# Transposes of the probabilities one by one between the matmuls of scores and values, in two layers of attention

## The diff under test

TensorE issues transpose i of the probabilities behind matmul i of the scores for the first half (four of six), and behind the value matmuls for the second half (four of six). If a slot has no scores or no values, the four come in a row. The waits of the transposes come along: for the probabilities ahead of the first, for pT_lo of the slot before ahead of each half. The scores still report as soon as their last matmul is issued, and the values too. ScalarE copies the first half ahead of the auxiliary evacuations and the second half behind the exponential. VectorE subtracts the first half ahead of the auxiliary reads and the second half behind the reciprocal.

```diff
--- before.py
+++ after.py
@@ -437,6 +437,13 @@
                         act.wait_ge(qk_bias_in, 16 * 2)
                     nc.scalar.activation(k_hi[j][:, cols], row, ACT.Identity, bias=bias).then_inc(aux_hi, 1)
 
+            def round_keys(m, half):
+
+                g, q = m // PER, m % PER
+                act.wait_ge(pT_ready[half], m + 1)
+                nc.scalar.activation(pT_hi[g % 2][:, PER * half:PER * (half + 1), P * q:P * (q + 1)],
+                                     pT[half][:], ACT.Copy).then_inc(pT_hi_ready[half], 1)
+
             for use, u in uses(-1, 0):
                 evacuate(use, u)
             for n in range(END):
@@ -448,8 +455,6 @@
                         act.wait_ge(x0_ready, g + 1)
                     act.wait_ge(y_ready, g + 1)
                     nc.scalar.activation(r_hi[s][:, cols], sums(g), ACT.Copy).then_inc(y_hi_ready, 1)
-                for use, u in uses(n, 0):
-                    evacuate(use, u)
                 g = group_at.get(n - 1, FIRST_GROUPS)
                 if g < FIRST_GROUPS:
                     s, cols = span(g)
@@ -460,10 +465,9 @@
                     g, q = m // PER, m % PER
                     if g >= 2 and q == 0:
                         act.wait_ge(y_ready, g - 1)
-                    for half in range(2):
-                        act.wait_ge(pT_ready[half], m + 1)
-                        nc.scalar.activation(pT_hi[g % 2][:, PER * half:PER * (half + 1), P * q:P * (q + 1)],
-                                             pT[half][:], ACT.Copy).then_inc(pT_hi_ready[half], 1)
+                    round_keys(m, 0)
+                for use, u in uses(n, 0):
+                    evacuate(use, u)
                 if n < SLOTS:
                     if n >= PBUFS:
                         act.wait_ge(pT_ready[1], n - PBUFS + 1)
@@ -471,6 +475,8 @@
                     nc.scalar.activation(probs[n % PBUFS][:], scores[n % 2][:], ACT.Exp,
                                          bias=neg_max[:, n:n + 1], accum_out=row_sum[:, n:n + 1]
                                          ).then_inc(exp_ready, 1)
+                if 0 <= m < SLOTS:
+                    round_keys(m, 1)
                 if n in values_at:
                     s, c = values_at[n]
                     rows = slice(PER * c, PER * (c + 1))
@@ -617,6 +623,15 @@
                     nc.vector.bn_aggr(mv[b // PAIR][:, b % PAIR, :], bn[b][:].rearrange("p a b -> p (a b)")
                                       ).then_inc(mv_ready, 1)
 
+
+            def remainder_keys(m, half):
+
+                g, q = m // PER, m % PER
+                dve.wait_ge(pT_hi_ready[half], m + 1)
+                rows, cols = slice(PER * half, PER * (half + 1)), slice(P * q, P * (q + 1))
+                nc.vector.tensor_tensor(pT_lo[g % 2][:, rows, cols], pT[half][:],
+                                        pT_hi[g % 2][:, rows, cols].bitcast(F32), ALU.subtract
+                                        ).then_inc(pT_lo_ready[half], 1)
 
             factor = float(C) ** -0.5
             dve.wait_ge(q_in, 16)
@@ -656,21 +671,16 @@
                                             negate=True).then_inc(max_ready, 1)
                 if measured < FIRST_GROUPS:
                     measure_group(measured)
+                m = n - LAG
+                if 0 <= m < SLOTS:
+                    remainder_keys(m, 0)
                 for use, u in uses(n, 0):
                     read_aux(use, u)
-                m = n - LAG
-                if 0 <= m < SLOTS:
-                    g, q = m // PER, m % PER
-                    for half in range(2):
-
-                        dve.wait_ge(pT_hi_ready[half], m + 1)
-                        rows, cols = slice(PER * half, PER * (half + 1)), slice(P * q, P * (q + 1))
-                        nc.vector.tensor_tensor(pT_lo[g % 2][:, rows, cols], pT[half][:],
-                                                pT_hi[g % 2][:, rows, cols].bitcast(F32), ALU.subtract
-                                                ).then_inc(pT_lo_ready[half], 1)
                 if n < SLOTS:
                     dve.wait_ge(exp_ready, n + 1)
                     nc.vector.reciprocal(inv_sum[:, n:n + 1], row_sum[:, n:n + 1]).then_inc(inv_ready, 1)
+                if 0 <= m < SLOTS:
+                    remainder_keys(m, 1)
                 for use, u in uses(n, 1):
                     read_aux(use, u)
                 if n in refine_at:
@@ -753,10 +763,26 @@
                         last = nc.tensor.matmul(row, ww[i][:], rr[b][:, cols], start=e == 0, stop=e == len(terms) - 1)
                 last.then_inc(aux_ready, 1)
 
+            def transpose_keys(m, i):
+
+                half = i // PER
+                if i == 0:
+                    pe.wait_ge(probs_ready, m + 1)
+                if i % PER == 0:
+                    if m >= 1:
+                        pe.wait_ge(pT_lo_ready[half], m)
+                    else:
+                        pe.wait_ge(*freed(in_bank[f"pT{half}"][-1]))
+                moved = nc.tensor.transpose(pT[half][:, i % PER, :], probs[m % PBUFS][:, i * P:(i + 1) * P], ident[:])
+                if i % PER == PER - 1:
+                    moved.then_inc(pT_ready[half], 1)
+
             pe.wait_ge(ident_ready, 1)
             for use, u in uses(-1, 0):
                 make_aux(use, u)
             for n in range(END):
+                m = n - LAG
+                turning = 0 <= m < SLOTS
                 if n < SLOTS:
                     s, i = n // TILES, n % TILES
                     j = s % 2
@@ -775,22 +801,17 @@
                                 pe.wait_ge(*freed(("k", s, c)))
                             last = nc.tensor.matmul(scores[n % 2][:, cols], qq[:, tile], kk[:, cols],
                                                     start=e == 0, stop=e == len(terms) - 1)
-                    last.then_inc(scores_ready, 1)
+                            if c == CHUNKS - 1 and e == len(terms) - 1:
+                                last.then_inc(scores_ready, 1)
+
+                            if turning and 0 < len(terms) * c + e <= PER:
+                                transpose_keys(m, len(terms) * c + e - 1)
+                elif turning:
+                    for i in range(PER):
+                        transpose_keys(m, i)
                 for use, u in uses(n, 0):
                     make_aux(use, u)
-                m = n - LAG
-                if 0 <= m < SLOTS:
-                    pe.wait_ge(probs_ready, m + 1)
-                    for half in range(2):
-                        if m >= 1:
-                            pe.wait_ge(pT_lo_ready[half], m)
-                        else:
-                            pe.wait_ge(*freed(in_bank[f"pT{half}"][-1]))
-                        for i in range(PER):
-                            a = (half * PER + i) * P
-                            last = nc.tensor.transpose(pT[half][:, i, :], probs[m % PBUFS][:, a:a + P], ident[:])
-                        last.then_inc(pT_ready[half], 1)
-
+                turned = PER
                 if n in pv_at:
                     g, key_tiles = pv_at[n]
                     first, tiles = groups[g]
@@ -816,8 +837,15 @@
                             last = nc.tensor.matmul(sums(g), vv[s % 2][:, i, :], pp[first // PER % 2][:, i, cols],
                                                     start=i == 0 and e == 0,
                                                     stop=i == TILES - 1 and e == len(terms) - 1)
-                    if key_tiles[-1] == TILES - 1:
-                        last.then_inc(y_ready, 1)
+                            if i == TILES - 1 and e == len(terms) - 1:
+                                last.then_inc(y_ready, 1)
+
+                            if turning and turned < TILES:
+                                transpose_keys(m, turned)
+                                turned += 1
+                if turning:
+                    for i in range(turned, TILES):
+                        transpose_keys(m, i)
                 for use, u in uses(n, 1):
                     make_aux(use, u)
```

## What the kernel has to compute

```python
def L0(x):                       # (4, 1024, 128)
    q, k, v = x @ wq + bq, x @ wk + bk, x @ wv + bv
    attn = softmax(128 ** -0.5 * q @ k.T)
    return (attn @ v) @ wp + bp + x

def L1(x):
    h = group_norm(x, gamma, beta)          # 32 groups, over all tokens of an image
    q, v, k = split(h @ w_qkv + b_qkv, 3)
    attn = softmax(scale * q @ k.T)
    return (attn @ v) @ w_out + b_out + x
```

## Baseline

| what | before |
|---|---|
| median of 3 executions | 312.46 us (311.77 to 312.47) |
| span of the profiled execution | 310.9 us |
| TensorE busy | 290.2 us (93%) |
| VectorE busy | 250.8 us (81%) |
| ScalarE busy | 190.6 us (61%) |
| GpSimd busy | 154.6 us (50%) |
| chain that ended last | TensorE 74%, VectorE 20%, ScalarE 2%, GpSimd 2% |
| row maximum neg_max, 64 times | mean 1219 ns |
| exponential, 64 times | mean 1124 ns, reading the row sum about 0.2 us more |
| copy to pT_hi, 128 times | mean 596 ns |
| subtraction to pT_lo, 128 times | mean 682 ns |
| GpSimd's multiplication, 64 times | mean 1896 ns |
| starts of the scores, 8 slots apart | 35.85 and 70.38 us, so 4.3 us a slot |

### Profiler output for the unedited kernel

How to read it: one execution, slowest core, us unless ns; L and a number is a source line. 1 busy time by engine, 2 the same in 40 slices (tenths; PEclk the granted TensorE clock), 3 DMA queues, 4 the chain that set the end, 5 groups by cost and what they waited for, 6 DMA issues and landing times.

```text
span 310.9 us, 4365 instructions
## 1 busy us (share of the span) xinstructions
PE 290.2 (93%) x1582; PEld 242.4 (78%) x1582; DVE 250.8 (81%) x411; ACT 190.6 (61%) x348; POOL 154.6 (50%) x99
## 2 busy tenths in 40 slices
PE   4999999999999975978999998979999999999995
PEld 3678888888888854865888886758888888888885
DVE  3679787887779999999877889999967687786742
ACT  3599777868587535455656764516765676556551
POOL 5299764857665642352553544432444424444420
PEclk9999999999999996899999999979999999999999
DMA  6101110100000000000000000001010001001012
GB/s 187 17 0 36 33 36 2 34 0 2 1 2 0 0 2 1 1 0 2 0 0 2 0 0 2 0 0 35 3 34 2 17 17 36 0 0 36 0 36 67
DMA packets 10708, 5.00 MB, mean 16 GB/s; under 512 B 1728, under 2 KB 10688, under 8 KB 10688
## 3 DMA queue, kind: packets, MB, share of 16 engines
q1 hardware_dynamic: 10480, 4.66, 5.5%
q10 hardware_dynamic: 144, 0.07, 0.1%
q0 software_dynamic: 64, 0.00, 0.0%
HBM read 2.63 MB, written 2.10 MB: 15 GB/s over the span
## 4 chain that ended last, share of the span: by engine, by line
PE 74%; DVE 20%; ACT 2%; POOL 2%; DMA 1%; issue 1%; DVEq 0%; ACTq 0%
PE y L816 23%; PE scores L776 23%; PE pT L791 15%; PE aux L753 6%; DVE neg_max L655 4%; DVE pT_lo L668 3%; DVE newton L500 2%; PE aux L734 2%; PE aux L730 2%; DVE guess L561 1%; POOL probs L387 1%; PE aux L698 1%; DVE wk_hi L581 1%; DVE dev_sq L550 1%; ACT probs L471 1%; DMA x_in<-in_x_dram 1%
## 5 line engine op out<-in xcount | busy, mean ns | idle before, releaser
L387 POOL TENSOR_TENSOR probs<-probs,inv_sum 128x1024 f32<-128x1024 f32 x64 | 121.3, 1896 | 137.3 <-DVE inv_sum L673 137.2
L655 DVE TENSOR_REDUCE neg_max<-scores 128x1 f32<-128x1024 f32 x64 | 78.0, 1219 | 21.7 <-PE scores L776 21.4
L668 DVE TENSOR_TENSOR pT_lo<-pT,pT_hi 128x512 fp32r<-128x512 f32 x128 | 81.9, 682 | 7.0 <-ACT pT_hi L465 6.9
L471 ACT ACTIVATE probs<-scores,neg_max 128x1024 f32<-128x1024 f32 x64 | 72.0, 1124 | 20.3 <-DVE neg_max L655 20.1
L465 ACT ACTIVATE pT_hi<-pT 128x512 fp32r<-128x512 f32 x128 | 69.2, 596 | 18.1 <-PE pT L791 18.0
L791 PE MATMUL pT<-ident,probs 128*128 128x128 f32 x512 | 66.7, 273 | 2.0 <-DVE pT_lo L668 1.5
L791 PEld LDWEIGHTS pT<-ident,probs 128*128 128x128 f32 x512 | 59.0, 141 | 9.0 <-issue 1.9
L816 PE MATMUL y<-pT_hi,v_hi 128*128 128x512 f32 (+1 forms) x128 | 55.4, 433 | 5.2 <-DVE r L606 2.8
L776 PE MATMUL scores<-k_hi,q_hi 128*128 128x512 f32 x128 | 52.2, 408 | 0.1
L776 PE MATMUL scores<-k_lo,q_hi 128*128 128x512 f32 x128 | 50.7, 396 | 0.1
L776 PE MATMUL scores<-k_hi,q_lo 128*128 128x512 f32 x128 | 50.6, 395 | 0.0
(11 more groups left out here) (147 smaller groups left out, 309.1 us busy)
## 6 DMA issues: line engine op xcount, KB each, us to landing
x_in<-in_x_dram SPq DMA_DIRECT2D x8, 256.0 KB, 3.0
out_dram<-o_tok SPq DMA_DIRECT2D x7, 256.0 KB, 2.3
out_dram<-o_tok SPq DMA_DIRECT2D x2, 128.0 KB, 1.8
w_in<-in_L_conv_w_qkv_dram SPq DMA_DIRECT2D x1, 192.0 KB, 3.0
w_in<-in_L_conv_wq_dram ACTq DMA_DIRECT2D x1, 64.0 KB, 2.6
w_in<-in_L_conv_wk_dram SPq DMA_DIRECT2D x1, 64.0 KB, 3.3
w_in<-in_L_conv_wv_dram SPq DMA_DIRECT2D x1, 64.0 KB, 2.8
w_in<-in_L_conv_wp_dram SPq DMA_DIRECT2D x1, 64.0 KB, 2.6
```

The costliest lines, as they stand in the source:

```text
L387: nc.gpsimd.tensor_tensor(pr[:], pr[:], inv_sum[:, n:n + 1].to_broadcast([P, N]), ALU.mult).then_inc(probs_ready, 1)
L471: nc.scalar.activation(probs[n % PBUFS][:], scores[n % 2][:], ACT.Exp, bias=neg_max[:, n:n + 1], accum_out=row_sum[:, n:n + 1]).then_inc(e ...
L655: nc.vector.tensor_reduce(neg_max[:, n:n + 1], scores[n % 2][:], AX.X, ALU.max, negate=True).then_inc(max_ready, 1)
L668: nc.vector.tensor_tensor(pT_lo[g % 2][:, rows, cols], pT[half][:], pT_hi[g % 2][:, rows, cols].bitcast(F32), ALU.subtract).then_inc(pT_lo ...
```

## Expected

It took TensorE to bound the kernel outside the group statistics and VectorE inside them. Statistics +8 us, full stretches +1 and start +1, about +10, less 1 for earlier exponentials, led to 321 us, range 311 to 331.

## Measured

Run time went up by 4.3%.

| | before | after |
|---|---|---|
| median | 312.47 us (311.77 to 312.76, 4 runs) | 325.47 us (324.71 to 325.91, 4 runs) |
| ratio | | 1.0427, 95% interval 1.0408 to 1.0446 |
| span of the profiled execution | 310.9 us | 324.2 us |
| TensorE, VectorE, ScalarE busy | 290.2, 250.8, 190.6 us | 294.3, 245.4, 198.2 us |

What follows compares the result with a forecast made beforehand.

Steps and rivals of the forecast that it cites:

- VectorE waits through the exponential, then for the copy, and then subtracts: In a statistics slot, VectorE idles until ScalarE's later second copy, then subtracts: up to 1.05 us more, about 0.5 at auxiliary reads.
- Some 14 slots, those of the statistics, are bound by VectorE and lose 8 us: In the group statistics stretches VectorE is the limit, so its extra waiting lengthens some 14 slots: +8 us.
- At the start +1 us: In the first slots, transposes inside the scores wait for probabilities and hold up the remaining scores: +1 us.
- In the full stretches +1 us: Outside the statistics, VectorE's cycle of 4.0 us plus about 0.4 nears TensorE's 4.3, so a few slots overrun: +1 us.
- A transpose between two matmuls pays the same 0.11 us: On TensorE, single transposes cost the same as in a row; 512 of them stay 56 us, nothing saved.
- The 1 us taken off for exponentials that start earlier: On ScalarE, exponentials now start earlier, which takes 1 us off the summed loss of about 10.
- The way to a faster kernel, by shorter waits: Rival: a shorter loop over scores, probabilities and transposes shrinks VectorE's waits and TensorE's gaps: about 308 us; faster given 0.19.

## Review

### Why the prediction was right on the time and wrong on the place

It said 321 us (311 to 331), slower; measured were 325.5 us, 13.0 above before. Direction and range held, but that the time came so near is in part luck. The forecast had +8 us in the statistics of the group normalisation and +2 elsewhere, with 1 taken off the whole; measured were -2.0 and +15.1, and the two misses offset each other.

**The main cause.** Before, transposes, copies and subtractions ran beside the path from one row maximum to the next. The change puts some of them on it, on all three engines: in slot 31 (of the 64 tiles of queries) a subtraction (0.59 us) and four transposes (0.47) turn 4.31 us into 5.37. Parts put in one after the other, each a kernel on the chip, add up to it: the second copy and subtraction behind exponential and reciprocal, with nothing else changed, 317.3 us (+4.8 over the 312.5 beside it); the copy and subtraction of the first half also ahead of the auxiliary work, 321.3 (+4.0; slot 31 goes from 4.30 to 4.91 us); the second half of the transposes between the value matmuls, 319.9 (-1.3, about the width of the noise); the first half of them between the scores, 325.5 (+5.6; slot 31 goes to 5.37). The prices hold only in this order. TensorE's new order alone took 336.3 us, so there the other two engines' new order wins 10.8 us back. Some 7 of them are the repair of a loop that the new place of the transposes makes (slots at the start took 4.53 us in it and take 3.64 in the kernel after), and 3.5 are gained in the statistics, by the effect told below.

**VectorE waits through the exponential, then for the copy, and then subtracts: mechanism right.** The prediction sized the cycle at 4.0 us, and with the second copy and subtraction moved alone the loop of row maximum 1.14, exponential 1.20, copy 0.50, subtraction 0.69 and hand-overs took 3.64 us a slot.

**Some 14 slots, those of the statistics, are bound by VectorE and lose 8 us: the step that failed.** These stretches (11 slots) became shorter, by 0.85 and 1.16 us, 2.0 together. The extra waiting was foreseen about right: outside its busy time VectorE stood 1.4 us in them before and 7.5 us after, 6.1 more. But its busy time fell by 8.1 us (37.70 to 33.13 and 30.21 to 26.70), and the prediction had put that at nothing. VectorE looked full before, at 37.70 of 38.53 us, but part of this was a wait for GpSimd. Before, a GpSimd multiplication and a VectorE operation on two columns began together and ended within 0.03 us of each other (timeline):

```profile
118.54 1.89 POOL L387 TENSOR_TENSOR probs<-probs,inv_sum 128x1024 f32<-128x1024 f32 x1 [3.39 <-DVE inv_sum L673]
118.56 1.90 DVE L500 TENSOR_TENSOR newton<-rstd_sq,half_var 128x2 f32<-128x2 f32 x1
```

The same place after, where the second subtraction follows the reciprocal:

```profile
125.67 1.89 POOL L387 TENSOR_TENSOR probs<-probs,inv_sum 128x1024 f32<-128x1024 f32 x1 [3.39 <-DVE inv_sum L681]
...
125.92 0.69 DVE L632 TENSOR_TENSOR pT_lo<-pT,pT_hi 128x512 fp32r<-128x512 f32 x1 [0.32 <-ACT pT_hi L444]
126.53 1.05 DVE L504 TENSOR_TENSOR rstd_sq<-rstd 128x2 f32<-128x2 f32 x1
127.61 0.16 DVE L506 TENSOR_TENSOR newton<-rstd_sq,half_var 128x2 f32<-128x2 f32 x1
```

The subtraction, which reads one of its inputs from PSUM, runs at its usual 0.69 us beside the multiplication, and the small operation behind it takes 1.05 us where one took 1.90, again to the end of the multiplication (127.56 us). The later subtraction fills time that was lost before. In the first of the two stretches the four kinds of such operations (dev_sq, guess, rstd_sq, newton) took 8.1 us before and 4.4 after. It was tested both ways. With the second copy and subtraction moved behind exponential and reciprocal and nothing else changed, the stretches were 0.81 and 1.25 us shorter than before. With them put back in the kernel after, the small operation took 1.90 us again and the stretches grew by 1.74 and 2.28 us. TensorE's clock is not the reason: with the new order on ScalarE and VectorE alone the granted clock of the first stretch was 0.91, as before, and the stretch was still 0.84 us shorter. The Trainium skill, page "SBUF — State Buffer", section "SBUF: two separate sides", says that VectorE and GpSimd share a port pair by an exclusive lock held for the whole instruction, among others where VectorE has two SBUF inputs and GpSimd reads SBUF. The traces agree (the operation on two columns took 0.16 us free and 1.90 beside the multiplication; the subtraction with an input in PSUM took 0.69 beside it).

**At the start +1 us: too small.** It was 5.7 us up to slot 8. The wait for GpSimd's probabilities inside the scores was seen, and slot 2 grew by 1.2 us. What was left out is that the 3.64 us loop acts at the start too, where slots took 2.6 to 3.4 us: the second copy and subtraction moved alone cost 4.1 us there.

**In the full stretches +1 us: too small.** They lost 9.5 us (2.3, 4.0 and 3.2). The prediction compared cycle lengths (4.0 and 0.4 against 4.3 us), and did not follow the path through a slot: the row maximum, the read that frees the auxiliary bank, the auxiliary matmuls, the scores. On it the change inserts a subtraction (0.59 us) and four transposes (0.47), so that slot 31 goes from 4.31 to 5.37 us. With the first half of the transposes put back behind the scores, four slots of this kind were each 0.46 to 0.48 us shorter.

**A transpose between two matmuls pays the same 0.11 us: nearly.** It is 0.116, as eight cost 0.058 us a slot more than in a row where TensorE is full. With the four of a half in a row at the same place the kernel took 324.0 us, so singleness costs at most 1.5 of the 13 us.

**The rest.** The 1 us taken off for exponentials that start earlier was measured by no run of its own. The way to a faster kernel, by shorter waits, did not open: ScalarE's waits for the transposes rose from 18.0 to 47.6 us, VectorE's for the copies from 6.9 to 22.4. TensorE's granted clock did rise in the first statistics stretch, from 0.91 to 1.00, but the stretch was as short, 37.69 us against 37.68, in the kernel where the clock stayed at 0.91.

### What to carry to other kernels

Before placing off-path work between the instructions of a path, walk the path through one slot with the work in it: a 0.6 us subtraction ahead of a read that frees a bank, or four transposes between scores, cost their full length in slot 31 even though the work is the same. A wait that moves with an instruction (here the transposes' wait for the slot before) can close a loop through three engines, and then a new order on the others may be both needed and costly, so test each engine's order alone. And ask what a full engine is busy with: an operation of 1.9 us that does 0.16 us of work has room for another.

### What the runs showed of the hardware

- A transpose of 128x128 in float32 is recorded with 272 ns (the median of the kernel before), but starts 109 ns behind the one before it. The Trainium skill, page "TensorE: Matmul & The Clock Gate", section "Part 4: PE-mode transpose", tells of about 275 ns in one kernel, beside a figure for bf16; the record here, in float32, agrees, and the distance of starts, which is what a row of them costs, is 0.4 of it.
- Between matmuls of 512 columns the cost of a transpose rises by about 7 ns, over eight in a row: eight single ones cost 0.058 us a slot more, four single ones and a row of four 0.033 (56.03 us for the slots 48 to 61, 55.60 before), two rows of four 0.020 (55.86).
- VectorE's operations on 128x2 elements took 0.14 to 0.16 us alone, and up to 1.91 us when they began beside a GpSimd multiplication of 1.89 us. The profile counts this time as busy: with another order the same 63 instructions were busy 33.13 us instead of 37.70.
